# The end of the keys' stage: a ring of three sets of key parts, the last slab by halves of the heads, and first maxima over two banks

### What does this kernel compute?

```python
def _fq_sym(x, axis):
    s = jnp.max(jnp.abs(x), axis=axis, keepdims=True) / 127.0
    s = jnp.maximum(s, 1e-08)
    q = jnp.clip(jnp.round(x / s), -127.0, 127.0) * s
    return x + jax.lax.stop_gradient(q - x)
...
B, N, C = x.shape                                    # 8, 56, 256
H, hd = (NUM_HEADS, HEAD_DIM)                        # 16, 16
q = (x @ Wq + bq).reshape(1, B * N, H, hd)
kv = (cond @ Wkv + bkv).reshape(1, -1, 2, H, hd)     # cond: 8 x 1500 x 256
k, v = (kv[:, :, 0], kv[:, :, 1])
...
q = _fq_sym(q, axis=-1)
k = _fq_sym(k, axis=-1)                              # a scale for each key and head
v = _fq_sym(v, axis=2)                               # a scale for each head and element, over all keys
attn = jnp.einsum('bhqd,bhkd->bhqk', q, k)
attn = jax.nn.softmax(attn.astype(jnp.float32), axis=-1)
attn = _fq_unsigned(attn, axis=-1)                   # steps of 1/255 of the row's largest
out = jnp.einsum('bhqk,bhkd->bqhd', attn, v)
```

### Which lines change?

- The three parts of a slab lie in a ring of three sets (before, one set, and another for the last slab), and the scratch of the stage (parts, rests, scales, the diagonal) lies in the space of the expert weights, of which six buffers are now one allocation. A set is waited for only when it comes round.
- The first three key slots lie outside the context slabs and are loaded during slabs 12 to 14; slots 3 and 4 follow at the end. The stores of the last two slabs are issued after slots 6 to 8.
- The division of the keys writes fp16 with the scale multiplied by 2^24, so that the write rounds to whole steps; the int16 tensor and the cast are gone.
- The last slab goes by halves of the heads: scales and steps of the first half, then of the second, whose steps are made by GpSimd and whose last subtraction is made from a copy in SBUF, by GpSimd too. The second halves of the last two slabs are turned into banks 4 and 5.
- A first maximum of the first head pair is one reduction over two banks. The chunks 0 to 11 are interleaved with the end of Keys3; chunks 12 and 13 come after the first two `second`.
- The maximum of the last slab's values is not merged into vmax; both are turned, and one reduction takes both.

Cut to its core:

```diff
...
@@ -1301,9 +1302,11 @@
     SLABS = B * KN // TILES
     ROWS = TILES * KP
     PAIRS = B * KN // 2
-    CTX_RING, PAIR_RING, K_RING = 2, 3, 3
+    CTX_RING, PAIR_RING, K_RING, PART_RING = 2, 3, 3, 3
+    STEP = 2.0 ** -24
     LAG = 2
     WIDTH = TILES * KP // 2
+    FIRST_SLOTS = 3
     def __init__(self, P, queries):
...
@@ -1329,22 +1331,25 @@
     def allocate(self):
         P = self.P
+        at = 0
+        def within_weights(words):
+            nonlocal at
+            at += words
+            return P.weights.space[:, at - words:at]
+        self.part = [[within_weights(2 * self.WIDTH).bitcast(BF16).rearrange("p (h a n) -> p h a n", h=2, a=2) for x in range(3)] for r in range(self.PART_RING)]
+        self.rest = [within_weights(2 * self.WIDTH).rearrange("p (a n) -> p a n", a=2) for h in range(2)]
+        self.scale, self.inv = ([within_weights(self.TILES * H)[0:KP] for r in range(2)] for n in range(2))
+        self.vdiag, self.ones, self.vinv = within_weights(2 * 128).rearrange("p (h n) -> p h n", h=2), within_weights(KP), within_weights(2)
         s = Scratch(P, "k3")
+        s.sb("first_slots", [128, self.FIRST_SLOTS * 1000])
         self.ctx = [s.sb(f"ctx{r}", [128, KT, self.ROWS]) for r in range(self.CTX_RING)]
         self.k = [None] * self.K_RING
         for r in (1, 2, 0):
             self.k[r] = s.sb(f"k{r}", [KP, self.TILES, D])[:]
-        self.whole = [s.sb(f"whole{r}", [KP, self.TILES, D], I16)[:] for r in range(2)]
-        self.last_parts = [P.weights.early[x][0].rearrange("p t c n -> p (t c n)")[:, 0:2 * self.WIDTH].bitcast(BF16).rearrange("p (h a n) -> p h a n", h=2, a=2)
-                           for x in range(3)]
-        self.steps = [w.bitcast(BF16) for w in self.whole]
-        self.scale, self.inv = ([s.sb(f"{n}{r}", [KP, self.TILES * H]) for r in range(2)] for n in ("scale", "inv"))
-        self.rest = [s.sb(f"rest{h}", [128, 2, self.WIDTH]) for h in range(2)]
-        self.part = [s.sb(f"part{x}", [128, 2, 2, self.WIDTH], BF16) for x in range(3)]
+        self.steps = [s.sb(f"steps{r}", [KP, self.TILES, D], FP16)[:] for r in range(2)]
         self.vmax = s.sb("vmax", [KP, D])
-        self.vinv, self.vdiag = s.sb("vinv", [128, 2]), s.sb("vdiag", [128, 2, 128])
-        self.ones = s.sb("ones", [128, KP])
         s.free()
...
+        last = self.SLABS - 1
         for s in range(self.SLABS + 1):
             before = s - self.LAG - 1
             if before >= 0:
                 store(before, (0,))
             if s >= 1 and s + self.CTX_RING - 1 < self.SLABS:
                 load(s + self.CTX_RING - 1)
+            if 0 <= s - last + self.FIRST_SLOTS < self.FIRST_SLOTS:
+                x3.load_first(sp, s - last + self.FIRST_SLOTS)
             if s == self.SLABS:
-                x3.sync_first(sp, range(x3.IN_CTX))
+                sp.wait_ge(self.kv_done, self.TILES * last)
+                x3.load_first(sp, self.FIRST_SLOTS)
             if before >= 0:
                 store(before, (1, 2))
-        s = self.SLABS - 1
-        x3.sync_first(sp, range(x3.IN_CTX, x3.IN_CTX + 1))
-        store(s - 1, (0,))
-        x3.sync_first(sp, range(x3.IN_CTX + 1, x3.FIRST_SLOTS))
-        x3.load_stored(sp, self.ROWS * (s - 1))
-        store(s - 1, (1,))
-        for x in range(3):
-            x3.load_part(sp, s - 1, x)
-        store(s - 1, (2,))
-        x3.load_part(sp, s, 0)
-        x3.load_part(sp, s, 1)
-        sp.wait_ge(self.turn_done, 2 * self.SLABS)
-        x3.load(sp, x3.NEXT_SLOT)
-        x3.load_part(sp, s, 2)
-        store(s)
+        x3.load_part(sp, last - 1, 0)
+        sp.wait_ge(self.kv_done, B * KN)
+        x3.load_first(sp, self.FIRST_SLOTS + 1)
+        x3.load_stored(sp, self.ROWS * (last - 1))
+        x3.load_part(sp, last - 1, 1)
+        x3.load_part(sp, last, 0)
+        x3.load_part(sp, last - 1, 2)
+        x3.load_part(sp, last, 1)
+        x3.load_part(sp, last, 2)
+        sp.wait_ge(self.turn_done, 2 * last)
+        for u in range(x3.STORED_SLOT + 1, x3.K_SLOTS):
+            x3.load(sp, u)
+        store(last - 1)
+        store(last)
...
@@ -1423,10 +1432,14 @@
         def turn(s, h):
             if h == 0 or s == self.SLABS - 1:
                 pe.wait_ge(self.khat_done, s + h + 1)
-            wait(pe, self.part0_done, 2 * s + h)
-            wait(pe, self.rest_done, 2 * s + h)
+            if (s, h) == (self.SLABS - 2, 1):
+                pe.wait_ge(self.kv_taken, 2 * self.PAIRS)
+            else:
+                taken = 2 * s + h - (s == self.SLABS - 1)
+                wait(pe, self.part0_done, taken)
+                wait(pe, self.rest_done, taken)
             for j in range(self.TILES):
-                last = nc.tensor.transpose(self.turn_ps[:, j // 3, (j % 3) * KP:(j % 3 + 1) * KP],
+                last = nc.tensor.transpose(self.turned(s, h)[:, j // 3, (j % 3) * KP:(j % 3 + 1) * KP],
                                            self.k[s % self.K_RING][:, j, h * 128:(h + 1) * 128], P.ident[0:KP, 0:KP])
             last.then_inc(self.turn_done, 1)
...
+            if t == B * KN - 3:
+                pe.wait_ge(self.kv_taken, 2 * (self.PAIRS - 2))
+                x3.first(pe, 0)
         s = self.SLABS - 1
         turn(s - 1, 0)
-        pe.wait_ge(self.kv_taken, self.PAIRS)
-        P.keep_busy(9, 5)
         turn(s - 1, 1)
+        x3.first(pe, 1)
+        x3.first(pe, 2, 9)
         turn(s, 0)
-        pe.wait_ge(self.queries.qS_ready, 1)
-        for g in range(2):
-            for k in range(2):
-                x3.first(pe, g, k)
-        P.keep_busy(2, 5)
+        for g in range(3, 9):
+            x3.first(pe, g, 2)
         turn(s, 1)
-        pe.wait_ge(self.vmax_turned, 1)
+        pe.wait_ge(self.vmax_ready, 1)
+        pe.wait_ge(self.rest_done, 2 * s + 1)
         for h in range(2):
-            last = nc.tensor.transpose(self.vscale_ps[:, h * KP:(h + 1) * KP], self.vmax[:, h * 128:(h + 1) * 128], P.ident[0:KP, 0:KP])
-        last.then_inc(self.vmax_turned, 1)
-        for k in range(2):
-            x3.first(pe, 2, k)
-        P.keep_busy(2, 5)
+            for a, largest in enumerate((self.vmax, self.row)):
+                last = nc.tensor.transpose(self.vmax_ps[:, h, a], largest[:, h * 128:(h + 1) * 128], P.ident[0:KP, 0:KP])
+        last.then_inc(self.vmax_ready, 1)
+        x3.first(pe, 9, 2)
+        x3.first(pe, 10, 2)
         pe.wait_ge(self.diag_done, 2)
         for h in range(2):
-            last = nc.tensor.matmul(self.vscale_ps[0:KP, 256 + h * 128:256 + (h + 1) * 128], self.ones[:], self.vdiag[:, h, :], start=True, stop=True)
+            last = nc.tensor.matmul(self.row_ps[:, h * 128:(h + 1) * 128], self.ones, self.vdiag[:, h, :], start=True, stop=True)
         last.then_inc(self.row_done, 1)
+        x3.first(pe, 11, 2)
     def scalar(self, act, x3):
         P, nc = self.P, self.P.nc
         def seed(q):
-            wait(act, self.kv_taken, q - self.PAIR_RING + 1)
+            wait(act, self.kv_taken, 2 * (q - self.PAIR_RING + 1))
...
+            wait(act, self.stored[0], 16 * (s - self.PART_RING + 1))
+            nc.scalar.activation(self.parts(0, s)[:, h], self.turned(s, h), ACT.Copy).then_inc(self.part0_done, 1)
         def second_part(s, h):
             act.wait_ge(self.rest_done, 2 * s + h + 1)
-            if s < self.SLABS - 1:
-                wait(act, self.stored[1], 16 * s)
-            nc.scalar.activation(self.parts(1, s)[:, h], self.rest[h][:], ACT.Copy).then_inc(self.part1_done, 1)
+            wait(act, self.stored[1], 16 * (s - self.PART_RING + 1))
+            nc.scalar.activation(self.parts(1, s)[:, h], self.rest[h], ACT.Copy).then_inc(self.part1_done, 1)
         act.wait_ge(self.loaded, 32)
         act.wait_ge(self.marked, 1)
...
@@ -1509,13 +1521,15 @@
         seed(2)
         for q in range(self.PAIRS):
             s, i = divmod(q, self.TILES // 2)
+            if s >= self.LAG and i == 2:
+                second_part(s - self.LAG, 1)
             take(q)
             if s >= self.LAG and i < 2:
                 first_part(s - self.LAG, i)
             if q + self.PAIR_RING < self.PAIRS:
                 seed(q + self.PAIR_RING)
-            if s >= self.LAG and i > 0:
-                second_part(s - self.LAG, i - 1)
+            if s >= self.LAG and i == 1:
+                second_part(s - self.LAG, 0)
         s = self.SLABS - 1
         first_part(s - 1, 0)
         first_part(s - 1, 1)
@@ -1523,6 +1537,9 @@
         second_part(s - 1, 1)
         first_part(s, 0)
         second_part(s, 0)
+        act.wait_ge(self.turn_done, 2 * s + 2)
+        act.wait_ge(self.part2_done, 2 * s)
+        nc.scalar.activation(self.rest[1], self.turned(s, 1), ACT.Copy)
         first_part(s, 1)
         second_part(s, 1)
...
     def parts(self, x, s):
-        return self.last_parts[x] if s == self.SLABS - 1 else self.part[x][:]
+        return self.part[s % self.PART_RING][x]
+    def turned(self, s, h):
```

(184 more changed lines are left out.)

33 lines of the change are left out of this document (14 added, 19 removed).

### What does the profiler show before the change?

The page is one execution under the profiler, slowest core; times in us unless marked ns, Lnnn a source line. Parts: engine busy times, 40 slices in busy tenths (PEclk is TensorE's granted clock), DMA queues, the critical chain, the costliest instruction groups (busy, mean ns, idle before and its releaser), DMA issues.

```text
span 608.0 us, 11460 instructions; the slowest of 8 cores (602.3 to 608.0 us)
## 1 busy us (share of the span) xinstructions
PE 565.7 (93%) x4349; PEld 309.6 (51%) x4349; DVE 416.4 (68%) x688; ACT 389.0 (64%) x680; POOL 174.3 (29%) x166
## 2 busy tenths in 40 slices
PE   5989989999999999999999999668999999998897
PEld 2566545466654444455454444334555555555443
DVE  1366537042443489899889989958999989997542
ACT  3235542952453757777777777332999999999731
POOL 2000010000000015544554554560344444444300
PEclk9999999999999999999999999859999999999999
DMA  8981990009721113565454454673444444439500
GB/s 218 285 198 40 239 229 2 2 1 234 205 79 60 52 51 127 155 195 157 152 184 172 152 164 141 159 221 102 111 120 129 126 111 121 130 103 302 193 2 4
DMA packets 51336, 82.50 MB, mean 136 GB/s; under 512 B 6046, under 2 KB 38207, under 8 KB 51282
## 3 DMA queue, kind: packets, MB, share of 16 engines
q1 hardware_dynamic: 51282, 81.77, 47.5%
HBM read 62.98 MB, written 18.49 MB: 134 GB/s over the span
## 4 chain that ended last, share of the span: by engine, by line
PE 81%; DVE 10%; ACT 3%; issue 3%; DMA 3%; POOL 0%; SPq 0%; DVEq 0%; ACTq 0%
PE banks L1419 25%; PE banks L1765 12%; PE banks L1799 7%; PE banks L344 4%; PE banks L364 4%; PE banks L1066 3%; PE banks L1429 3%; PE banks L1810 2%; DVE x_largest L1910 2%; PE banks L632 2%; PE banks L637 2%; PE banks L646 2%; DVE x_r8T L1924 2%; DMA k_parts<-k_part 2%; PE banks L357 2%
## 5 line engine op out<-in xcount | busy, mean ns | idle before, releaser
L1419 PE MATMUL banks<-k_wkv,k_ctx 128*125 128x512 f32 x384 | 170.4, 593 | 1.3 <-ACT banks L1482 1.3
L1910 DVE TENSOR_REDUCE x_largest<-banks 112x1 f32<-112x500 f32 x192 | 122.6, 674 | 11.4 <-PE banks L1765 9.8
L1879 ACT ACTIVATE x_steps<-banks,x_bias,q_pair_scale 112x1000 uint16<-112x1000 f32 x96 | 113.7, 1184 | 24.0 <-PE banks L1765 19.9
L1765 PE MATMUL banks<-x_kS,q_qS 96*112 96x500 bf16 x384 | 111.3, 385 | 1.7 <-DVE x_largest L1910 1.3
L1419 PEld LDWEIGHTS banks<-k_wkv,k_ctx 128*125 128x125 f32 x384 | 69.6, 188 | 78.8 <-issue 78.6
L1901 POOL TENSOR_TENSOR x_v<-values,k_row 125x256 f16<-125x256 f32 x96 | 67.5, 725 | 98.4 <-PE banks L1810 97.6
L1555 POOL TENSOR_TENSOR k_k<-k_scale,k_whole 125x1536 f32<-125x1536 f32 x15 | 42.1, 2809 | 105.4 <-DVE k_whole L1600 105.4
L1799 PE MATMUL banks<-ident,x_steps 112*128 112x112 bf16 x768 | 53.3, 212 | 6.3 <-DVE x_r8T L1924 3.5
L1552 POOL TENSOR_TENSOR k_part<-k_rest,k_part 128x750 bf16<-128x750 f32 x30 | 47.4, 1579 | 39.9 <-ACT k_part L1502 39.9
L1799 PEld LDWEIGHTS banks<-ident,x_steps 112*128 112x128 bf16 x768 | 43.8, 99 | 28.4 <-issue 12.8
L1489 ACT ACTIVATE k_k<-banks 125x512 f32<-125x512 f32 x48 | 28.7, 597 | 46.2 <-PE banks L1419 46.2
(11 more groups left out here) (281 smaller groups left out, 771.0 us busy)
## 6 DMA issues: line engine op xcount, KB each, us to landing
x_kS<-k_parts SPq DMA_DIRECT2D x47, 375.0 KB, 3.4
k_parts<-k_part SPq DMA_DIRECT2D x45, 375.0 KB, 3.6
k_ctx<-in_all_ctxT SPq DMA_DIRECT2D x16, 750.0 KB, 5.0
w_in<-in_f_w_in SPq DMA_DIRECT2D x16, 384.0 KB, 5.6
w_down<-in_f_w_down SPq DMA_DIRECT2D x16, 192.0 KB, 6.4
w_in<-in_f_w_in SPq DMA_DIRECT2D x6, 352.0 KB
w_in<-in_f_w_in SPq DMA_DIRECT2D x4, 512.0 KB
k_parts<-w_in SPq DMA_DIRECT2D x3, 375.0 KB, 5.1
```

The source lines that it names most:

```text
L1419: last = nc.tensor.matmul(self.kv_ps[t // 2 % self.PAIR_RING][:, t % 2, :], self.ctx[s % self.CTX_RING][:, c, j * KP:(j + 1) * KP], self.w ...
L1765: return self.P.nc.tensor.matmul(bank, self.queries.qS[:, g // self.NC, :], slot[:, at:at + KC], start=True, stop=True)
L1879: nc.scalar.activation(self.steps[g % 2][:, 0:self.CHUNK].rearrange("p (k n) -> p k n", k=2), self.score_ps[g % 2], ACT.Exp, bias=self.bia ...
L1910: nc.vector.tensor_reduce(self.largest[:, p % 2, 2 * c + k:2 * c + k + 1], self.first_bank(g, k), X_AXIS, ALU.max).then_inc(self.max_done, 1)
```

### What were the times without the change?

| quantity | before |
|---|---|
| time, median of 3 runs | 611.72 us (610.57 to 612.37) |
| profiled execution: time, and span of its slowest core | 609.79 us, 608.0 us |
| spans of the eight cores | 602.3 to 608.0 us |
| busy: TensorE, VectorE, ScalarE, GpSimd | 93%, 68%, 64%, 29% |
| the chain that ended last, by engine | TensorE 81%, VectorE 10%, ScalarE 3%, issue 3%, DMA 3% |
| costliest group: projection, L1419 | 170.4 us, x384 |
| first maxima, L1910 | 122.6 us, x192, 674 ns each |
| division of the keys, L1592, and the cast after it, L1600 | 16 of each in the stage; L1592 takes 33.4 us |

### What happened to the run time?

The kernel now needs 0.58% less time.

The ratio of the changed kernel's time to that of the kernel before is 0.9942 (95% interval 0.9917 to 0.9967): 3.5 us less of 611.7, or about 608.2 us, where 601.2 was predicted.

A forecast was written before the change was run, and what follows sets the result against it. VectorE's queue was taken to set the first exponential: 23.2 us of work plus 2.5 us of waits start it 11.0 us earlier, 0.5 is given back, so 611.7 - 10.5 = 601.2 us, range 598 to 606.

The forecast's parts named there:

- The direction: End of the keys' stage, not the matmuls, sets the first exponential; it starts 11.0 us earlier; chance of faster 0.94.
- The sum of VectorE's work: VectorE's queue from 385.5 on: maxima 12.3, scales and steps 3.9, subtractions 2.8, values' maximum 2.8, rest 1.4; 23.2 us.
- The waits in front of the first exponential: First half's turn through GpSimd, and TensorE waiting for the diagonal before chunk 11: 2.5 us, exponential near 411.2.
- The part given back behind the first exponential: Chunks 12 and 13 come after the first exponential: 2.4 us of maxima mostly under two exponentials, giving back 0.5 us.
- The store that ScalarE waited for: Before the first exponential ScalarE loses 5.82 us to a store of the only parts set; the change removes that wait.
- That the maxima of only 12 chunks are needed first: Ahead of the first exponential the change asks for only 12 chunks, not 14.
- The other side: Key slots, stores and part loads meet, first chunks wait for slots, the 10 us are lost: 614 us; slower chance 0.03.

### Why the direction was right and the size was not

The kernel took 3.5 us less, where 10.5 were predicted, and two losses make up nearly all of the difference. In front of the first exponential, TensorE's program put a piece of work that was ready behind six chunks that each wait for VectorE; moving it up brought 4.0 us. Behind the first exponential TensorE ran at its lower clock for some 8 us, which cost 3.0 us. "In front" is the time from the start of the last projection matmul to the first exponential, "behind" the time from there to the last exponential.

- **The direction: right.** The prediction said that the end of the keys' stage, not the matmuls, sets the first exponential, and that this start comes earlier. It came 7.2 us earlier, from 37.8 to 30.6 us behind the last projection matmul, and the kernel took 0.9942 (0.9917 to 0.9967) of its time. By the account of busy and idle time on core 3, VectorE's work ahead of the first exponential fell from 30.78 to 23.50 us, with nearly the same idle time (7.4 and 6.6 us). How the gain divides over the parts of the change is only partly shown: undoing the ring of part sets lost 1.3 us, putting chunks 12 and 13 back lost 1.3, and the rest was not undone by itself.
- **The sum of VectorE's work: right.** The prediction put 23.2 us into this queue from the last slab's scales on, and 23.07 were measured from there. One term was added up wrong, without weight: 11 maxima at 1.1 us are 12.1 and not 12.3, and they took 12.7. That this queue alone sets the end did not hold. With the late turn repaired, taking another 2.77 us of work from VectorE moved the exponential by 0.7 us only, and most of the rest became waits for TensorE.
- **The waits in front of the first exponential: too small. This is the first step that failed.** The prediction put them at 2.5 us from the last slab's scales on, and VectorE idled 5.8 there. It named the mechanism, TensorE waiting for the diagonal of the value scales behind ScalarE's last parts before it issues chunk 11, and did not follow it back: the turn (TensorE's transposes) of the second half of the heads of the last slab stands behind chunks 3 to 8 in TensorE's program, so keys ready at 395.81 were turned at 401.30, and VectorE waited 3.70 us for chunk 11 on core 3, 2.5 to 3.3 on the others. With that turn issued after chunk 5 the exponential came 4.0 us earlier, 26.6 us behind the last projection matmul, which is the 11 us earlier that were predicted. The low clock had a smaller part in these waits: with TensorE kept busy, and the turn left where it was, the start came 1.0 us earlier.
- **The part given back behind the first exponential: put at 0.5 us, and it was 4.0 (149.8 to 153.8). This is the second step that failed.** The prediction counted maxima of chunks 12 and 13 and left out that the kernel before had busy matmuls ahead of its late chunks and the changed one has none there. TensorE's granted clock was 1.00 in the 8.4 us behind the first exponential before and 0.51 after. With the turn issued early, one program in one execution showed both: a core at 1.00 took 150.9 us for the whole phase and one at 0.50 took 153.9, so the clock costs 3.0 us. What is left, 150.9 against 149.8, is 1.1 us, which by subtraction falls to the two deferred chunks. Keeping TensorE busy in its waits, with nothing else changed, brought 1.00 back, and 2.6 us.
- The two misses make 3.8 us in front (11.0 predicted, 7.2 measured) and 3.5 behind (0.5 and 4.0), and 601.2 + 7.3 is 608.5, against 608.2 measured. With both repairs, the two cores that can be read showed 26.1 to 26.2 us in front and 151.1 to 151.2 behind, so the losses are separate.
- **The store that ScalarE waited for (5.82 us before): its removal was right, its weight was not.** With the ring undone and all else kept, ScalarE waited 1.83 us on core 3, of which the store added 0.5, and the exponential came 1.3 us later. Before the change it weighed more: the two cores that waited least for the store, 2.63 and 3.34 us, took 34.7 and 34.4 us in front, and the six that waited 4.1 to 5.8 us took 37.2 to 38.5. So how much of the 7.2 us is the store's depends on what else is in place.
- **That the maxima of only 12 chunks are needed first brought nothing in sum.** With the maxima of chunks 12 and 13 put back ahead of the first exponentials, 1.3 us were lost in front and 1.9 won behind, where the granted clock stayed low at 0.59 to 0.66.
- **The other side, named with 614 us (slots, stores and part loads meet and hold up first chunks): did not come about.** DMA was near fully busy from 396 to 404 us, and no chunk waited for its slot. It showed only once the exponential came 4.7 us earlier, with the early turn and the last slab's value maximum left out: four cores then waited 0.26 to 2.01 us for a slot behind the first exponential.
- On the clock: in the 3.7 us ahead of the first exponential TensorE was busy for 2.25 us and was granted 0.50; in the 8.4 us behind it, it was busy for 8.04 and granted 0.51, and from there on 1.00. The Trainium skill ("TensorE: Matmul & The Clock Gate", section "What's actually happening") says that the array's clock is gated to half when TensorE has been idle and passed in full when it has been busy. The trace agrees in that the half clock follows the stretch with gaps; the full clock came only behind the 8.4 us of nearly unbroken work.
- The maximum over two banks took 1.19 us alone and 1.15 per chunk back to back, against 1.21 for two of one bank (9.67 us for 16); merging by itself saves 0.06 us a chunk. The Trainium skill ("VectorE: DVE Perf Modes", section "The TRN2 errata — SBUF-src ops pay a fixed extra latency per instruction") gives 120 cycles plus one per element at 0.96 GHz from PSUM, by which an estimate is 1.17 us for 1000 elements and 0.65 for 500. The trace agrees for one reduction (1.19 and 0.67 us), but reductions issued back to back start every 0.60 us where one lasts 0.67, so that part of the fixed cost seems hidden already and merging saves little.

What stays open: why, in the kernel with the early turn, three cores were granted 1.00 behind the first exponential and five 0.50 to 0.64 with the same program. It began in the 4 us ahead of it, where the three were granted 1.00 and the five 0.80 to 0.90.

### What carries over to other kernels?

When work is interleaved into an in-order engine's program, follow the oldest dependence through it: a ready turn behind six chunks that each wait for another engine cost 4.0 us here, and moving one line gave them back. When matmuls that only keep TensorE busy are dropped, price the lower clock in the phase that follows as well, since it cost 3.0 us here, behind the stretch that the change was about. And a piece of work deferred past the first output is paid there if the phase behind is as full: look at both sides before counting it.

### What did the runs show of the hardware that was not expected?

- The same program (the changed kernel with the early turn) in one execution was granted 0.50 on four cores, 0.64 on one and 1.00 on three in the 8.4 us behind the first exponential, and the phase behind took 153.7 to 153.9, 152.9 and 150.8 to 151.1 us. The kernel before shows a split in front: 34.4 and 34.7 us on two cores with a mean clock of 0.991, and 37.2 to 38.5 on the six at 0.985 to 0.988. There the clock is not the only difference, as the two also waited less for a store of parts (3.34 and 2.63 us against 4.1 to 5.8).
- VectorE writes a product straight to fp16, 125 x 1536 elements, in 1.76 us in each of 15 slabs. The int16 write took 1.76 us in the last slab and 2.16 at the median of the 16; why it took longer there is open. With the scale multiplied by 2^24 the fp16 write gives the whole steps, and the cast of 0.56 us is gone.
